# The opening stage of an adaLN attention and FFN kernel: order of the x loads, number of staging slots, eviction of h and summing order of the first projections

## The diff under test

Tile 3 of x gets a buffer of its own (`xc[0]`) and all of the first four tiles are issued ahead of the weights. The first 56 chunks go through eight staging slots, the four new ones being in the space of `wt[3]`, which Wpost fills later. The sums of `ca` are interleaved with the statistics of tiles 0 to 3. The h of block 0 is evicted chunk by chunk, tiles 0 and 1 on DVE, 2 and 3 on ScalarE, with three casts of Wq between. Q of block 0 is summed chunk-outer over eight banks, and K of block 0 over seven and one at the end; it now comes ahead of Q of block 1. Tiles 4 to 6 are transposed between the chunks of K. The rest of the program is the same, but for slot numbers and semaphore counts.

```diff
@@ -57,6 +57,7 @@
 ORDER = [(n, c) for n in ("ca", "sa", "wq", "wk", "wv", "wrel", "ga", "wpost") for c in range(8)]
 ORDER += [x for b in range(1, 5) for s in sorted(STG_AT[b]) for x in STG_AT[b][s]]
 POS = {x: n for n, x in enumerate(ORDER)}
+EARLY = 56
 KIND = dict(STAGE)
 
 
...
@@ -153,18 +154,32 @@
     a_cst, a_cast, a_q, a_v, a_bd = sem("act_const"), sem("act_cast"), sem("act_q"), sem("act_v"), sem("act_bd")
     a_tanh, a_exp, a_ln, a_rc = sem("act_tanh"), sem("act_exp"), sem("act_ln"), sem("act_rcp")
     a_re, a_ka, a_th = sem("act_relu"), sem("act_ka"), sem("act_tanh_r")
+    d_h0, a_h0 = sem("dv_h0"), sem("act_h0")
     g_pow, g_z = sem("pool_pow"), sem("pool_zero")
     USED = {"cast": a_cast, "mod": d_mod, "gate": d_wg}
 
     def h3(buf, a, n):
         return buf[:].rearrange("p (c w) -> p c w", c=8)[:, :, a:a + n]
 
+    stage_buf = [t[:] for t in st] + [wt[3][:, 2048 * i:2048 * i + 2048].bitcast(F32) for i in range(4)]
+
+    def slot_of(n):
+        return n % 8 if n < EARLY else (n - EARLY) % 4
+
+    def fill_of(n):
+        return n // 8 + 1 if n < EARLY else EARLY // 8 + (n - EARLY) // 4 + 1
+
+    def before_in_slot(n):
+        return n - 8 if n < EARLY else (EARLY - 8 + n - EARLY if n < EARLY + 4 else n - 4)
+
     def xbuf(n):
+        if n == 3:
+            return xc[0], s_xc[0], 0
         if n < NTILE:
-            return xt[n % 3], s_xt[n % 3], n // 3
+            return (xt[n], s_xt[n], 0) if n < 3 else (xt[(n - 4) % 3], s_xt[(n - 4) % 3], (n - 4) // 3 + 1)
         t = n - NTILE
         if t // 3 % 2 == 0:
-            return xt[t % 3], s_xt[t % 3], len([m for m in range(NTILE) if m % 3 == t % 3]) + t // 6
+            return xt[t % 3], s_xt[t % 3], (6, 5, 5)[t % 3] + t // 6
         return (gt, acc, xc[1])[t % 3], s_xf[t % 3], t // 6
 
     def ln_rows(n):
@@ -221,7 +236,7 @@
             r = ln_rows(n)
             t.wait_ge(d_xn, n + 1)
             if n >= 4:
-                t.wait_ge(d_he, n if n > 4 else 1)
+                t.wait_ge(*((d_he, n - 4) if n > 4 else (a_q, 5)))
             if n == 0:
                 t.wait_ge(s_ld["id"], 16)
             for ct in range(8):
...
@@ -357,14 +370,54 @@
             transposes(n)
         column(0, "ca")
         column(1, "sa")
-        for i in range(8):
-            qk_unit("q", 0, i)
-            if i in (2, 4, 6):
-                transposes(3 + i // 2)
+
+        qp = [pd(("q", 0, i), a_q, i + 1) for i in range(3)]
+        qp += [PA[1][:, 512:1024], PT[:].bitcast(F32), PA[0][:, 0:512], PA[0][:, 512:1024], PA[1][:, 0:512]]
+
+        def q_first(ct, ots):
+            for ot in ots:
+                m = t.matmul(out=qp[ot][:, 0:BLK[0][1]], lhsT=wt[0][:, 1024 * ct + 128 * ot:1024 * ct + 128 * ot + 128],
+                             rhs=hb[0][:, CW * ct + 12:CW * ct + 12 + BLK[0][1]], start=(ct == 0), stop=(ct == 7))
+                BANK[("q", 0, ot)] = qp[ot]
+                if ct == 7:
+                    m.then_inc(p_q, 1)
+
+        for ct in range(3):
+            t.wait_ge(d_h0, ct + 1)
+            t.wait_ge(a_h0, ct + 1)
+            t.wait_ge(a_cast, USE_NO["wq"] + ct + 1)
+            q_first(ct, range(4))
+        t.wait_ge(d_h0, 8)
+        t.wait_ge(a_h0, 8)
+        for ct in range(3):
+            q_first(ct, range(4, 7))
+        t.wait_ge(a_h0, 9)
+        for ct in range(3):
+            q_first(ct, range(7, 8))
+        for ct in range(3, 8):
+            t.wait_ge(a_cast, USE_NO["wq"] + ct + 1)
+            q_first(ct, range(8))
+
+        kp = [pd(("k", 0, i), d_k, i + 1) for i in range(3)]
+        kp += [PA[0][:, 0:512], PA[0][:, 512:1024], PA[1][:, 0:512], PA[1][:, 512:1024]]
+        for ct in range(8):
+            t.wait_ge(a_cast, USE_NO["wk"] + ct + 1)
+            for ot in range(7):
+                if ct == 0 and ot >= 3:
+                    t.wait_ge(a_q, (6, 7, 8, 4)[ot - 3])
+                m = t.matmul(out=kp[ot][:, 0:BLK[0][1] + 12],
+                             lhsT=wt[1][:, 1024 * ct + 128 * ot:1024 * ct + 128 * ot + 128],
+                             rhs=hb[0][:, CW * ct:CW * ct + BLK[0][1] + 12], start=(ct == 0), stop=(ct == 7))
+                BANK[("k", 0, ot)] = kp[ot]
+                if ct == 7:
+                    m.then_inc(p_k, 1)
+            if ct in (3, 5, 7):
+                transposes(4 + ct // 2 - 1)
+        qk_unit("k", 0, 7)
         for i in range(8):
             qk_unit("q", 1, i)
-        for i in range(16):
-            qk_unit("k", i // 8, i % 8)
+        for i in range(8):
+            qk_unit("k", 1, i)
         relk()
         v_unit(0, 0)
         for gn in range(4):
@@ -469,11 +522,16 @@
             v.tensor_scalar(out=xn[n % 2][0:r, :], in0=x[0:r, :], scalar1=mv[n % 3][0:r, 0:1],
                             scalar2=mv[n % 3][0:r, 3:4], op0=ALU.subtract, op1=ALU.mult).then_inc(d_xn, 1)
 
+        def h0_evict(n, ct):
+            b, at, lo, m = ln_dests(n)[0]
+            return v.tensor_scalar(out=hb[b % 3][:, CW * ct + at:CW * ct + at + m], in0=pt_of(n)[:, 128 * ct + lo:128 * ct + lo + m],
+                      scalar1=col["ca"][:, ct:ct + 1], scalar2=col["sa"][:, ct:ct + 1], op0=ALU.mult, op1=ALU.add)
+
         def evict(n):
             sc, sh = (col["ca"], col["sa"]) if n < NTILE else (col["cb"], col["sb"])
             v.wait_ge(p_tr, n + 1)
-            if n in (0, NTILE):
-                v.wait_ge(d_col, 2 if n == 0 else 4)
+            if n == NTILE:
+                v.wait_ge(d_col, 4)
             if n < NTILE and ln_dests(n)[-1][0] >= 3:
                 v.wait_ge(p_v, 8 * ln_dests(n)[-1][0] - 16)
             if n == NTILE:
@@ -497,16 +555,16 @@
 
         def mod(name, ct):
             n = POS[(name, ct)]
-            v.wait_ge(s_st[n % 4], 16 * (n // 4 + 1))
+            v.wait_ge(s_st[slot_of(n)], 16 * fill_of(n))
             if ct == 0:
                 if name in ("sa", "ga", "cb", "sb", "gb"):
                     v.wait_ge(*{"sa": (p_col, 1), "ga": (p_col, 2), "cb": (p_gate, 2), "sb": (p_col, 3),
                                 "gb": (p_col, 4)}[name])
-                v.tensor_scalar(out=acc[:], in0=st[n % 4][:], scalar1=cS[:, 0:1], scalar2=None,
+                v.tensor_scalar(out=acc[:], in0=stage_buf[slot_of(n)], scalar1=cS[:, 0:1], scalar2=None,
                                 op0=ALU.mult).then_inc(d_mod, 1)
             else:
                 v.wait_ge(d_mod, USE_NO[name] + ct)
-                v.scalar_tensor_tensor(out=acc[:], in0=st[n % 4][:], scalar=cS[:, ct:ct + 1], in1=acc[:],
+                v.scalar_tensor_tensor(out=acc[:], in0=stage_buf[slot_of(n)], scalar=cS[:, ct:ct + 1], in1=acc[:],
                                        op0=ALU.mult, op1=ALU.add).then_inc(d_mod, 1)
 
         def column(i, name):
...
@@ -661,20 +721,26 @@
         stats(0)
         stats(1)
         norm(0)
+        mod("ca", 0)
         stats(2)
         norm(1)
-        mod("ca", 0)
+        mod("ca", 1)
+        stats(3)
         norm(2)
-        for ct in range(1, 8):
+        mod("ca", 2)
+        norm(3)
+        for ct in range(3, 8):
             mod("ca", ct)
-        stats(3)
-        norm(3)
         column(0, "ca")
         for ct in range(8):
             mod("sa", ct)
         column(1, "sa")
-        for n in range(4):
-            evict(n)
+        v.wait_ge(d_col, 2)
+        v.wait_ge(p_tr, 4)
+        for ct in range(8):
+            for n in (0, 1):
+                i = h0_evict(n, ct)
+            i.then_inc(d_h0, 1)
         v.wait_ge(s_ld["tm"], 16)
         for n in (4, 5, 6):
             stats(n)
@@ -755,12 +821,12 @@
         def cast(name, ct):
             n = POS[(name, ct)]
             w = {"wq": 0, "wk": 1, "wv": 2, "wrel": 4, "wr": 4, "wk2": 0}[name]
-            a.wait_ge(s_st[n % 4], 16 * (n // 4 + 1))
+            a.wait_ge(s_st[slot_of(n)], 16 * fill_of(n))
             if name == "wr" and ct == 0:
                 a.wait_ge(p_rel, 1)
             if name == "wk2" and ct == 0:
                 a.wait_ge(p_q, 40)
-            a.copy(out=wt[w][:, 1024 * ct:1024 * ct + 1024], in_=st[n % 4][:]).then_inc(a_cast, 1)
+            a.copy(out=wt[w][:, 1024 * ct:1024 * ct + 1024], in_=stage_buf[slot_of(n)]).then_inc(a_cast, 1)
 
         def q_evict(b, ot):
             n = BLK[b][1]
@@ -846,7 +912,24 @@
         a.activation(out=cQ[:, 2:3], in_=cQ[:, 1:2], func=AF.Ln, scale=1.0, bias=c1F[:, 0:1]).then_inc(a_cst, 1)
         a.wait_ge(s_ld["c"], 16)
         a.activation(out=cTH[:], in_=cC[:], func=AF.Tanh, scale=0.5).then_inc(a_cst, 1)
+        def h0_evict(n, ct, part):
+            b, at, lo, m = ln_dests(n)[part]
+            return a.activation(out=hb[b % 3][:, CW * ct + at:CW * ct + at + m],
+                                in_=pt_of(n)[:, 128 * ct + lo:128 * ct + lo + m], func=AF.Identity,
+                                scale=col["ca"][:, ct:ct + 1], bias=col["sa"][:, ct:ct + 1])
+
+        cast("wq", 0)
+        a.wait_ge(d_col, 2)
+        a.wait_ge(p_tr, 4)
         for ct in range(8):
```

(54 more changed lines are left out.)

## The computation

```python
mod = (silu(c) @ wmod).reshape(4, 6, 1, -1)
sa, ca, ga, sb, cb, gb = (mod[:, i] for i in range(6))
ga, gb = (clamped away from zero)
h = layernorm(x) * (1 + ca) + sa
x = x + ga * attn(h)      # 8 heads of 128; chunks of 12 with the 12 before; tanh soft cap; relative positions
h = layernorm(x) * (1 + cb) + sb
x = x + gb * ffn(h)       # sigmoid(xr @ W_r.T) * (square(relu(xk @ W_k.T)) @ W_v.T), xr and xk mix in the row before
return x                  # x: (4, 4096, 1024) float32
```

## Baseline

| | |
|---|---|
| time, median of 3 runs | 696.01 us |
| the profiled execution | 701.68 us, span 700.1 us |
| PE, DVE, ACT busy | 79%, 60%, 42% of the span |
| chain that ended last, by engine | PE 42%, DVE 23%, DMA 18%, issue 8%, ACT 6% |
| in the first 180 us: PE, DVE, ACT busy | 99.2, 92.7, 60.6 us |
| loads, first 130 us | 29.36 MB, mean 226 GB/s |
| idle PE before the projections of h, ended by a cast of a weight chunk | 14.1 us |

### One profiled run, no edit

How to read it: one execution, slowest core, us unless ns; L and a number is a source line. 1 busy time by engine, 2 the same in 40 slices (tenths; PEclk the granted TensorE clock), 3 DMA queues, 4 the chain that set the end, 5 groups by cost and what they waited for, 6 DMA issues and landing times.

```text
span 700.1 us, 10198 instructions; the slowest of 8 cores (687.4 to 700.1 us)
## 1 busy us (share of the span) xinstructions
PE 551.9 (79%) x3248; PEld 321.8 (46%) x3248; DVE 420.9 (60%) x862; ACT 296.0 (42%) x404; POOL 53.0 (8%) x83
## 2 busy tenths in 40 slices
PE   1022779785869979998997899488599798989897
PEld 0021335454644546656664566244244353545352
DVE  5656523347653755386946548513477797979672
ACT  1004546432773857364445666565115132332321
POOL 3000000010110011001200010000000101010000
PEclk9999999986899999989999999889899899999999
DMA  7857949996454866763681097212305031221120
GB/s 217 259 177 224 295 131 258 284 255 195 156 162 140 220 201 193 232 205 128 182 274 50 33 254 237 78 61 91 127 1 179 3 115 68 93 88 77 49 91 34
DMA packets 31059, 107.04 MB, mean 153 GB/s; under 512 B 4944, under 2 KB 5392, under 8 KB 31008
## 3 DMA queue, kind: packets, MB, share of 16 engines
q1 hardware_dynamic: 28960, 101.20, 46.4%
q0 software_dynamic: 2048, 5.21, 2.9%
HBM read 88.58 MB, written 17.81 MB: 152 GB/s over the span
## 4 chain that ended last, share of the span: by engine, by line
PE 42%; DVE 23%; DMA 18%; issue 8%; ACT 6%; SPq 1%; DVEq 1%; POOL 0%; ACTq 0%; POOLq 0%
PE PD L259 9%; PE PD L341 7%; PE PA L428 5%; PE PD L269 5%; PE PD L428 4%; PE PA L311 3%; DMA xt<-x2d 3%; DVE h L485 3%; DMA st<-wmod 3%; DVE q L616 3%; DVE st L636 2%; DVE acc L509 2%; DMA st<-wq 2%; DMA gate<-x2d 2%; DVE bst L455 2%
## 5 line engine op out<-in xcount | busy, mean ns | idle before, releaser
L259 PE MATMUL PD<-h,wt 128*128 128x420 bf16 (+2 forms) x640 | 131.0, 361 | 27.8 <-ACT wt L763 14.1
L259 PEld LDWEIGHTS PD<-h,wt 128*128 128x128 bf16 x640 | 64.6, 104 | 82.8 <-issue 41.0
L763 ACT CAST wt<-st 128x1024 bf16<-128x1024 f32 x48 | 51.4, 1076 | 68.7 <-DMA st<-wq 54.7
L269 PE MATMUL PD<-wt,h 128*120 128x512 bf16 (+1 forms) x320 | 77.2, 398 | 1.4 <-ACT bds L788 1.4
L341 PE MATMUL PD<-wt,av 128*128 128x512 bf16 (+1 forms) x272 | 65.0, 396 | 0.0
L509 DVE SCALAR_TENSOR_TENSOR acc<-st,c_s,acc 128x1024 f32<-128x1024 f32 x42 | 53.8, 1280 | 15.0 <-DMA st<-wmod 13.6
L898 POOL TENSOR_TENSOR mv<-mv,c_nh 128x1 f32<-128x1 f32 (+1 forms) x34 | 28.1, 825 | 452.8 <-DVE mv L460 452.8
L228 PE MATMUL PT<-c_id,xn 128*128 128x128 bf16 (+1 forms) x248 | 20.3, 229 | 50.8 <-DVE xn L469 49.9
L583 DVE TENSOR_TENSOR xc<-PD,xc 128x512 f32<-128x512 f32 (+1 forms) x34 | 23.3, 688 | 61.0 <-PE PD L341 54.0
L269 PEld LDWEIGHTS PD<-wt,h 128*120 128x120 bf16 (+1 forms) x320 | 42.8, 138 | 29.5 <-issue 6.5
L545 DVE TENSOR_SCALAR k<-PD 128x420 bf16<-128x420 f32 (+1 forms) x40 | 23.9, 599 | 51.5 <-PE PD L259 51.4
(11 more groups left out here) (105 smaller groups left out, 841.4 us busy)
## 6 DMA issues: line engine op xcount, KB each, us to landing
st<-wmod SPq DMA_DIRECT2D x48, 512.0 KB, 5.6
xt<-x_in SPq DMA_DIRECT2D x16, 512.0 KB, 8.7
st<-wk SPq DMA_DIRECT2D x16, 512.0 KB, 7.9
st<-wv SPq DMA_DIRECT2D x16, 512.0 KB, 5.6
xc<-x_in SPq DMA_DIRECT2D x16, 512.0 KB, 6.0
x2d<-xc SPq DMA_DIRECT2D x16, 512.0 KB, 2.8
out<-st SPq DMA_DIRECT2D x16, 512.0 KB, 3.0
xt<-x2d SPq DMA_DIRECT2D x9, 512.0 KB, 7.6
```

The costliest lines, as they stand in the source:

```text
L259: m = t.matmul(out=ps[:, 0:n], lhsT=w[:, 1024 * ct + 128 * ot:1024 * ct + 128 * ot + 128], rhs=hb[b % 3][:, CW * ct + lo:CW * ct + lo + n] ...
L269: mm = t.matmul(out=ps[0:m, 0:512], lhsT=hb[b % 3][:, CW * ct + g0:CW * ct + g0 + m], rhs=wt[2][:, 1024 * ct + 512 * hf:1024 * ct + 512 * ...
L763: a.copy(out=wt[w][:, 1024 * ct:1024 * ct + 1024], in_=st[n % 4][:]).then_inc(a_cast, 1)
```

## Expected

The prediction took the kernel to be bound by its loads where the change acts. The position projection would come 132.5 - 113 = 19 us earlier, less 2 us for clock and waits: 696 - 17 = 679 us, range 671 to 689.

## Measured

The kernel now needs 1.5% more time.

| | before | after |
|---|---|---|
| time, median | 695.96 us | 708.35 us |
| ratio | | 1.0152, 95% interval 1.0124 to 1.0180 |
| span of the profiled execution, core 0 | 700.1 us | 706.6 us |

Medians are over all executions; some of them (of before one, 754.46 us) ran in a slower state of the chip, and the ratios leave these out. The two medians are 12.4 us apart (1.78%), while the ratio on record gives 1.52%, or 10.6 us; the loss against before is taken as the latter. The profiled execution of before (701.68 us) is above its median, so the two traces differ by less, 6.7 us.

A forecast was written before the change was run, and what follows sets the result against it.

The forecast's parts named there:

- The sa column near 50 us, Q of block 0 ends by about 68: Opening: x first ends the sa column near 50 us, some 6 us earlier; Q of block 0 ends by about 68.
- The first DMA gaps: Loads from 20 to 40 us: 211 GB/s against 290 reached, as four slots make loads wait; the change removes these gaps.
- K of block 0 by about 80: PE in the opening: K of block 0 is done in the shadow of the loads, ending by about 80 us.
- Two passes are left from about 83 us: PE's long run: two passes of about 12 us instead of three, from about 83 us to near 108.
- The Wrel loads from about 91 us, the projection near 113: Wrel loads get Wv's slots from about 91 us; eight 2 us chunks and a cast: projection near 113, 19 us earlier.
- What follows is left as it is and shifts with it: Behind the position projection: scores, posts and FFN stay unchanged and shift with the projection's 19 us gain.
- The 2 us taken off for a clock that falls where PE is dense: Deduction from the 19 us gain: 2 us for the clock falling where PE is dense and for waits on other loads.
- The way to the slower side: ACT queue: 24 evictions ahead of Wq casts delay slots, Wk, Wv, Wrel, and eight queued loads land later; 698 us.
- The 5%: Chance given to a slower kernel, 0.05; faster by over 2% had 0.57, within 2% 0.38.

## Review

### Why the prediction was wrong

The forecast was 679 us, 17 below before; 708.35 us were measured, a ratio of 1.0152. The main cause is the order of the work after the rebuilt start. Tiles 4 to 6 are transposed late, between the chunks of K of block 0, so PE's long run with Q of block 1 starts at 103.5 us instead of 93.6, and the first output of that Q is evicted at 108.4 instead of 96.2 (means of the cores). ScalarE has the casts of Wv queued behind the first five of these evictions. The loads of Wrel need the slots that those casts free. The DMAs therefore stand still from 88 to 116 us, and the position projection, which needs Wrel, starts at 134.9 instead of 131.6. With tiles 4 to 6 transposed early the kernel took 699.2 us, with the Wv casts moved ahead of the Q evictions 700.1, with both 691.9, against 708.4.

- "The sa column near 50 us, Q of block 0 ends by about 68": right, about 50.5 and 68.5 us on core 0. The first DMA gaps went as foreseen, with 303 GB/s from 20 to 40 and 318 from 40 to 60 us, against 211 and 233 before.
- "K of block 0 by about 80": wrong. Seven of its eight outputs had their sums by about 94.5 us, the last only at about 106. The first chunk of K needs the banks (accumulators) in which the eight outputs of Q lie, and ScalarE evicts these in turn with the Wk casts, one pair in 1.44 us; PE does hardly anything from 68.5 to 78.4 us. The granted clock falls in that pause (PEclk 0.59 from 72 to 76 and 0.50 from 76 to 80 us, where 0.50 is 1.2 GHz of 2.4), and behind it four matmuls take twice the 0.73 us that they take later (in the first two rows the last three numbers are granted clock, DMA share and GB/s):

```profile
72.00:76.00 4.00, 0.49 (x1) 0.10 (x1) 0.97 (x2) 4.00 (x6) 0.55 (x1) 0.59 0.99 305
76.00:80.00 4.00, 2.15 (x7) 0.92 (x7) 0.00 (x0) 3.19 (x5) 0.00 (x0) 0.50 1.00 324
...
80.36 1.44 PE PA L408 x4
...
84.24 0.73 PE PA L408 x4
```

  On the clock the Trainium skill ("TensorE: Matmul & The Clock Gate", section "HAM oscillation — how this bites in real kernels") says that idle gaps send TensorE back to the low clock. The trace agrees, with the clock at 0.50 behind the pause and 1.44 us against 0.73.
- "Two passes are left from about 83 us": this is the step that failed, by 20 us: the long run started at 103.5. I had given tiles 4 to 6 no time and no place. They are a chain of 6.5 us each (eviction, statistics, the power on GpSimd, normalisation, transpose). Before, it ran between the units of Q of block 0, from 76.7 us. In the changed kernel its first transpose stands after the fourth chunk of K, at 84.8 us, so the third is evicted only at 102.8. With the tiles placed early and K still ahead the run started at 95.2 us and ended at 120.3. With K of block 0 back behind Q and the three tiles straight after Q of block 0, it started at 93.6 us and the ratio was 1.0054. So in the changed kernel K ahead won nothing: the two passes after it ended at 129.9 us, as the three had before (130.2).
- "The Wrel loads from about 91 us, the projection near 113": wrong by 22 us, 134.9. I had seen that the Wrel loads wait for the Wv casts, but placed those by the wrong start of Q. The first Wv cast came at 114.6 us (mean), while ScalarE idled 29 us. The term itself was near: 20.3 us from that cast to the projection, where 91 to 113 is 22. Its parts as written, eight chunks at 2 us and a cast, add up to 108, not 113. The Trainium skill ("Perfetto Trace Analysis", section "Tensor Engine Instruction (MATMUL, LD_WEIGHTS)") says that ScalarE's queue is strictly first in, first out. The trace agrees: ScalarE idled 29 us before the eviction with casts of landed chunks standing behind it, and moving these ahead brought the projection to 128.8 us.
- "What follows is left as it is and shifts with it": half right. From tile 7 on it held, 527.0 us against 527.5. But from the projection to the matmuls of the ga gate it took 29.0 us instead of 24.6. With ga through four slots instead of eight it was 26.6 us, so about 2.4 of the 4.4 us go with the eight loads in flight; the rest I read as lower clock (a mean of 0.77 from 134 to 165 us against 0.85), which no run took apart. The 2 us taken off for a clock that falls where PE is dense are shown by no run: where PE of before was busy all the time, from 100 to 128 us, the clock was 1.00, and in the changed kernel it was low behind pauses.
- The way to the slower side was named for the wrong part: the 24 evictions of h on ScalarE. They did not delay Wq (Q ended on time). What held Wrel back was the eviction of the next Q. The 5% were for slower by over 2%; the measured 1.5% fall under "within 2%", which had 38%, and lie far outside the range of 671 to 689.

Even with both orders mended the kernel gains 0.6%, not the 2.4% forecast. The long run still starts at 95.0 us and not at 83: tile 4 can be transposed only at 74.0 us, when the fifth output of Q has left the bank that it shares with the tiles, K's first chunk waits to 78.3, and the two tiles behind follow their chain. The projection comes at 120.8 us, 10.8 earlier than before and not 19; 8.6 us of this are left at tile 7, and 4.2 in the ratio.

What stays open: up to tile 7 the profiles show 7.7 to 9.3 us lost, while the ratio stands for 10.6. Both profiled executions of the kernel before (701.7 and 699.5 us) are slower than its median in the comparison, 696.0, and its median itself moved from 696.8 to 701.6 us between two chips, so I leave the rest of 1 to 3 us unassigned.

### What to carry to other kernels

More staging slots help only as far as their chunks are used in time: ask for each load which instruction frees its slot, and what stands ahead of that instruction in its engine's program order. When an opening is rebuilt, the work that was hidden between the old units (here three tiles of 6.5 us each) needs a new place, as early as its inputs allow; casts of data that has landed belong ahead of evictions that wait for matmuls. Work moved ahead of a late chain is worth nothing until the chain is early too: with the tiles late the run ended at 129.9 us with a pass taken out of it and at 130.2 with all three, with the tiles early and that pass taken out at 120.3.

### What the runs showed of the hardware

Small writes to device memory took 7.6 us to landing while 512 KB loads ran through eight slots beside them, and 5.9 with those loads through four; with eight slots and the loads further along they took 5.6, so it is the loads under way that go with it and not the number of slots. (The kernel before, with four slots, had 6.5.) And the DMAs reached 341 GB/s over 20 us with the casts early, above the 290 GB/s that I had taken for their pace from the kernel before.
